# Turning every block by TensorE instead of by DMA in a linear-attention and 1.58-bit feed-forward layer

**Trace summary.** One profiled execution on the slowest core, in us unless ns is written; L12 is line 12 of the kernel. 1 busy time (PEld: TensorE's weight loads), 2 busy tenths in 40 slices (PEclk: granted clock), 3 DMA queues, 4 the chain that ended last, 5 costly groups with the idle time before them and its releaser, 6 DMA issues.

```text
span 1888.4 us, 38795 instructions; the slowest of 8 cores (1872.1 to 1888.4 us)
## 1 busy us (share of the span) xinstructions
PE 1656.1 (88%) x12452; PEld 930.0 (49%) x12548; DVE 1295.3 (69%) x2127; ACT 1035.7 (55%) x1559; POOL 591.5 (31%) x334
## 2 busy tenths in 40 slices
PE   0268888888888888975999999999999999999997
PEld 0246666666666666652444444444444444444443
DVE  3257678888777789773767676767676666767673
ACT  1356666666666666653545454645455555554542
POOL 2025555444554544551121212121212121212120
PEclk9579999999999999897999999999999999999999
DMA  5988887777887687755435353534344443444342
GB/s 151 328 214 185 183 204 174 183 179 175 205 207 183 166 199 182 169 124 162 110 93 117 90 112 91 117 90 112 93 109 97 105 101 101 101 101 101 101 101 56
DMA packets 380426, 267.69 MB, mean 142 GB/s; under 512 B 323456, under 2 KB 323584, under 8 KB 380096
## 3 DMA queue, kind: packets, MB, share of 16 engines
q1 hardware_dynamic: 375552, 256.67, 56.0%
q0 software_dynamic: 4672, 8.52, 1.5%
HBM read 143.35 MB, written 44.04 MB: 99 GB/s over the span
## 4 chain that ended last, share of the span: by engine, by line
PE 64%; DMA 12%; issue 8%; DVE 7%; ACT 5%; SPq 3%; POOL 1%; ACTq 0%; DVEq 0%; POOLq 0%
PE PY L702 24%; PE PH L693 23%; DMA scr_g<-GO 6%; PE PYW L727 6%; PE PB L540 6%; PE PA L540 4%; DVE X L757 1%; ACT WST L1115 1%; DMA B2BC<-b 1%; DVE W2Q L827 1%; DMA W1Q<-Wq 1%; ACT WI L1123 1%; DMA WST<-w2t 1%; SPq L341 1%; DVE PX L932 1%
## 5 line engine op out<-in xcount | busy, mean ns | idle before, releaser
L693 PE MATMUL PH<-W1Q,XQF 128*128 128x512 fp8e4 x2048 | 454.7, 383 | 22.3 <-DVE HG L963 12.2
L702 PE MATMUL PY<-W2Q,HQF 128*128 128x512 fp8e4 x2048 | 455.0, 380 | 6.4 <-DMA HQF<-HQB 6.4
L693 PEld LDWEIGHTS PH<-W1Q,XQF 128*128 128x128 bf16 x2048 | 201.8, 99 | 270.0 <-issue 33.4
L702 PEld LDWEIGHTS PY<-W2Q,HQF 128*128 128x128 bf16 x2048 | 200.9, 98 | 250.2 <-issue 10.2
L522 POOL TENSOR_TENSOR XB<-XRES,B2BC 128x1024 f32<-128x1024 f32 x32 | 75.0, 2343 | 764.9 <-DVE RES L1039 764.9
L1241 ACT ACT_TABLE_LOAD x32 | 41.1, 1283 | 290.6 <-DVE HG L963 290.6
L963 DVE SCALAR_TENSOR_TENSOR HG<-PH,A1ALL,B1BC 128x1024 f32<-128x1024 f32 x128 | 163.1, 1275 | 24.5 <-DMA B2BC<-b 20.7
L532 PE MATMUL PA<-XNT,WK 128*128 128x128 bf16 x2048 | 121.8, 221 | 48.7 <-ACT WK L1135 44.7
L1256 ACT ACTIVATE HQI<-HG,QS 128x1024 int8<-128x1024 f32 x128 | 136.5, 1136 | 45.7 <-DVE QS L1027 45.7
L1241 ACT ACTIVATE HG<-HG 128x1024 f32<-128x1024 f32 x128 | 134.7, 1053 | 46.7 <-DVE HG L963 46.4
L970 DVE TENSOR_REDUCE HMX<-HG 128x1 f32<-128x1024 f32 x128 | 155.5, 1214 | 6.1 <-ACT HG L1241 1.8
(11 more groups left out here) (164 smaller groups left out, 2478.6 us busy)
## 6 DMA issues: line engine op xcount, KB each, us to landing
WST<-w1t SPq DMA_DIRECT2D x64, 512.0 KB, 4.4
WST<-w2t SPq DMA_DIRECT2D x64, 512.0 KB, 4.4
X<-x SPq DMA_DIRECT2D x32, 512.0 KB, 6.2
XRES<-x SPq DMA_DIRECT2D x32, 512.0 KB, 4.7
y<-YOUT SPq DMA_DIRECT2D x32, 512.0 KB, 2.7
scr_xq<-XQI POOLq DMA_DIRECT2D x32, 256.0 KB, 2.4
QZ<-QT SPq DMA_DIRECT2D x64, 128.0 KB, 5.5
scr_g<-GO SPq DMA_DIRECT2D x32, 256.0 KB, 5.9
```

The costliest lines, as they stand in the source:

```text
L693: m = e.matmul(PH[pr % 2][:, ns * 512:(ns + 1) * 512], XQF[c % 2][:, kt, :], W1Q[:, lo:lo + 512], start=(kt == 0), stop=(kt == 7))
L702: m = e.matmul(PY[:, ns * 512:(ns + 1) * 512], HQF[:, kt, :], W2Q[:, kt * E + ns * 512: kt * E + (ns + 1) * 512], start=(kt == 0), stop=(k ...
```

**Old kernel.**

- time, median of 3 runs: 1898.87 us (1894.48 to 2080.8)
- profiled execution: time, span: 1889.92 us, 1888.4 us
- TensorE busy, whole span: 1656.1 us (88%)
- VectorE, ScalarE, GpSimd busy: 69%, 55%, 31%
- TensorE and VectorE busy in 125 to 500 us (attention): 327.49 and 294.41 of 375 us
- TensorE and VectorE busy in 900 to 1850 us (feed-forward): 948.42 and 651.96 of 950 us
- mean busy share of the DMA engines in these two stretches: 0.81 and 0.42

**Reference program.**

```python
# x: (8, 4096, 1024); 16 heads of 64; feed-forward width 4096
xn = layernorm(x)
q = l2norm(xn @ Wq); k = l2norm(xn @ Wk); v = xn @ Wv          # per head
alpha = exp(-exp(A_log) * softplus(xn @ Wa + dt_bias))
cum = cumsum(log(alpha + 1e-8), axis=time)
scores = (q @ k.T) * tril(exp(cum_i - cum_j))
att = rmsnorm_per_head(scores @ v) * rms_w
att = (att * silu(xn @ Wg)) @ Wo
def bitlinear(x, w, b):                   # both operands rounded
    xr = rmsnorm(x)
    s = 127 / clip(max|xr| per row, 1e-5)
    xq = clip(round(xr * s), -128, 127) / s
    m = clip(mean|w|, 1e-5); wq = clip(round(w / m), -1, 1) * m
    return xq @ wq.T + b
y = x + att + bitlinear(gelu(bitlinear(xn, w1, b1)), w2, b2)
```

**Patch.** All DMA transposes become TensorE transposes (a matmul with the identity) into halves of PSUM tiles that are in use otherwise, and copies by VectorE or ScalarE bring them to SBUF. The first pass keeps mean and 1/deviation of every row. Centring, row maximum, and rounding move into the second pass, where x is read once for them and for the residual. On ScalarE the decay logs come ahead of the copy of the attention output; VP has two buffers and is made an iteration earlier. The four projections are loaded first into 16 slots and cast as the first block needs them; Wo follows in iterations 1 to 4, and the rounding of w1 and w2 moves by one iteration. The biases are loaded before the barrier, and the barrier waits move behind the first products of the second pass.

```diff
+    PAT, PBT = PA[:].bitcast(BF16)[:, 1024:2048], PB[:].bitcast(BF16)[:, 1024:2048]
+    PTT = PT[:].bitcast(BF16)[:, 256:512]
+    PYT = [PYW[:].bitcast(BF16)[:, i * 1024:(i + 1) * 1024] for i in range(2)]
...
+        def load_p(n):
+            k, i = n // 8, n % 8
+            if k >= 2:
+                e.wait_ge(s_cast[i % 2], 4 * (k - 2) + i // 2 + 1)
+            dw = W4[k][0] if k < 4 else dWo
+            e.dma_start(out=slot(n), in_=dw[i * 128:(i + 1) * 128, :]).then_inc(d_stg[n % 16], 16)
...
+            if c == NCH + 1:
+                e.wait_ge(s_g, NCH)
+                e.dma_start(out=B1BC[:], in_=dB1.broadcast_to([128, FF])).then_inc(d_bias, 16)
+                e.dma_start(out=B2BC[:], in_=dB2.broadcast_to([128, E])).then_inc(d_bias, 16)
...
+        def turn(dst, src, n, s):
+            for j in range(n):
+                m = e.transpose(dst[:, j * 128:(j + 1) * 128], src[:, j * 128:(j + 1) * 128], IDB[:])
             m.then_inc(s, 1)
...
+        def turn_quarter(b, q):
+            e.wait_ge(s_hqb, 4 * b + q + 1)
+            if q == 2:
+                e.wait_ge(s_hqfd, 2 * b + 1)
+            elif q == 3:
+                e.wait_ge(s_hqfa, 2 * b + 1)
+            elif b:
+                e.wait_ge(s_res, b)
+            turn(PYT[q % 2], HQB[:, q * 1024:(q + 1) * 1024], 8, s_t)
+
+        def turn_rows(c):
+            e.wait_ge(s_xqb, c + 1)
+            if c >= 2:
+                e.wait_ge(s_hqfa, 2 * (c - 1))
+            turn(PYT[1], XN, 8, s_tx)
...
-                for pr in range(4):
-                    hidden(c, pr)
-            if b >= 0:
-                if b == 0:
-                    e.wait_ge(d_wo, 16 * 8)
+                e.wait_ge(s_xnt, NCH + c + 1)
+            for q in range(4):
+                if c < NCH:
+                    hidden(c, q)
+                if b >= 0:
+                    turn_quarter(b, q)
+            if b < 0:
+                for n in ("dve", "act", "pool"):
+                    e.wait_ge(s_enda[n], 1)
+                turn_rows(1)
+            else:
                 if b:
                     e.wait_ge(s_yout, b)
                 quarter(b, 0)
+                e.wait_ge(s_atg, b + 1)
+                e.wait_ge(s_hqfd, 2 * b + 2)
+                turn(PYT[0], ATG, 8, s_t)
                 quarter(b, 1)
+                if c + 1 < NCH:
+                    turn_rows(c + 1)
                 quarter(b, 2)
...
+        def top(c):
+            rr = RRA[:, c:c + 1]
+            e.wait_ge(s_xm, c + 1)
+            bch.on(e.reduce_max(out=col["xmx"], in_=XM[:], axis=AX, apply_absolute_value=True))
...
+        def turned(c):
+            e.wait_ge(s_xq, c + 1)
+            e.wait_ge(s_tx, NCH + c)
+            e.tensor_copy(out=XN[:], in_=XQI[:]).then_inc(s_xqb, 1)
...
+        def evacuate(b, q):
+            e.wait_ge(s_t, 5 * b + q + 1)
+            if b:
+                e.wait_ge(s_py, 4 * (b - 1) + q + 1)
+            e.tensor_copy(out=HQF[:, q * 8:(q + 1) * 8, :].rearrange("p k t -> p (k t)"),
+                          in_=PYT[0]).then_inc(s_hqfd, 1)
...
             if not first:
                 cast(b, 2)
+                evacuate(b, 0)
                 cast(b, 3)
...
             if not last:
                 bias(c, 2)
+            if not first:
+                evacuate(b, 2)
+            if not last:
                 largest(c, 1)
                 bias(c, 3)
+                if c + 1 < NCH:
+                    top(c + 1)
                 largest(c, 2)
...
                 power(c)
                 largest(c, 3)
-            if not last:
                 scales(c)
+                if c + 1 < NCH:
+                    turned(c + 1)
+            if not first:
+                evacuate_att(b)
+            if c + 1 < NCH:
+                rows(NCH + c + 1)
             if not first:
                 finish(b)
```

More of the change, by code:

```diff
@@ L79, in build_program @@
     W2Q = sb("W2Q", [128, 32 * E], F8)
-    SXI = sb("SXI", [128, NCH])
+    X = [sb("X%d" % i, [128, E]) for i in range(2)]
+    XN = sb("XN", [128, E], BF16)
+    XNT = [sb("XNT%d" % i, [128, 8, 128], BF16) for i in range(2)]
+    MV = sb("MV", [128, 2 * NCH])
+    RSA = sb("RSA", [128, NCH])
+    RRA = sb("RRA", [128, NCH])
+    NMA = sb("NMA", [128, NCH])
+    A1ALL = sb("A1ALL", [128, NCH])
+    IDB = sb("IDB", [128, 128], BF16)
     Q2E = sb("Q2E", [128, NCH * 16])
@@ L106, in build_program @@
     CL10 = sbA("CL10", [128, 1])
[L107 to L110, removed]
     ST6 = sbA("ST6", [128, 12])
-    MV = sbA("MV", [128, 2])
-    FC = {n: sbA("f_" + n, [128, 1])
-          for n in ("xmx", "lnv", "rs", "m2", "l2", "r2", "t1", "ru", "qx")}
+    LNV = sbA("LNV", [128, 1])
     KT = [sbA("KT%d" % i, [128, E], BF16) for i in range(2)]
@@ L120, in build_program @@
     VB = [sbA("VB%d" % i, [128, E], BF16) for i in range(2)]
-    VP = sbA("VP", [128, E], BF16)
+    VP = [sbA("VP%d" % i, [128, E], BF16) for i in range(2)]
     GO = sbA("GO", [128, E], BF16)
@@ L157, in build_program @@
     HG = sbB("HG", [128, FF])
+    DUMPB = sbB("DUMPB", [128, E], BF16)
+    HMX = sbB("HMX", [128, 4])
+    HSS = [sbB("HSS%d" % i, [128, 4]) for i in range(2)]
+    bcoln = ["xmx", "tx", "ru", "qx", "mxh", "ssh", "m2h", "sqm", "r2h", "t1", "rm2"]
+    BCOL = {n: sbB("b_" + n, [128, 1]) for n in bcoln}
+    QS2 = [sbB("QS2_%d" % i, [128, 1]) for i in range(2)]
+    A2 = [sbB("A2_%d" % i, [128, 1]) for i in range(2)]
+    WO = sbB("WO", [128, 8192], BF16)
     HQI = [sbB("HQI%d" % i, [128, FF], I8) for i in range(2)]
@@ L177, in build_program @@
     YOUT = [sbB("YOUT%d" % i, [128, E]) for i in range(2)]
[L178 to L186, removed]
+    PH0 = psB("PH0", [128, 1024])
     PY = psB("PY", [128, 1024])
+    PH = [PH0, psB("PH1", [128, 1024])]
     PYW = psB("PYW", [128, 1024])
     d_const, d_bias = sem("d_const"), sem("d_bias")
-    d_stg = [sem("d_stg%d" % i) for i in range(8)]
+    d_stg = [sem("d_stg%d" % i) for i in range(16)]
     d_wa, d_swo, d_wo = sem("d_wa"), sem("d_swo"), sem("d_wo")
-    d_x, d_xnt, d_lt, d_wst = sem2("d_x"), sem2("d_xnt"), sem2("d_lt"), sem2("d_wst")
-    d_qz, d_kz, d_sxq, d_sg, d_satt = (sem("d_qz"), sem("d_kz"), sem("d_sxq"),
-                                       sem("d_sg"), sem("d_satt"))
+    d_x, d_wst = sem2("d_x"), sem2("d_wst")
+    d_qz, d_sg, d_satt = sem("d_qz"), sem("d_sg"), sem("d_satt")
+    s_tx, s_xnt = sem("s_tx"), sem("s_xnt")
+    s_tk, s_kz, s_tl, s_lt = sem("s_tk"), sem("s_kz"), sem("s_tl"), sem("s_lt")
     s_cast = sem2("s_cast")
@@ L232, in build_program @@
     s_enda = {n: sem("s_enda_" + n) for n in ("pe", "act", "dve", "pool")}
[L235 to L240, removed]
+    d_atb, d_gbb, d_y = (sem2("d_" + n) for n in ("atb", "gbb", "y"))
+    s_t = sem("s_t")
+    s_hqfd = sem("s_hqfd")
+    s_hqfa = sem("s_hqfa")
+    s_atgf = sem("s_atgf")
+    s_xm, s_qx, s_xq, s_xqb = sem("s_xm"), sem("s_qx"), sem("s_xq"), sem("s_xqb")
     s_ph = sem("s_ph")
@@ L257, in build_program, with slot @@
     W4 = [(dWk, WK), (dWq, WQ), (dWv, WV), (dWg, WG)]
-    SLOT = W1Q[:].bitcast(F32)
+    SLOTA, SLOTB = W1Q[:].bitcast(F32), W2Q[:].bitcast(F32)
+    def slot(n):
+        half = SLOTB if (n // 8) % 2 else SLOTA
+        return half[:, (n % 8) * 1024:(n % 8 + 1) * 1024]
     WOB = W2Q[:].bitcast(BF16)
@@ L298, in load_w @@
             e.dma_start(out=WST[n % 2][:], in_=piece(n)[0]).then_inc(d_wst[n % 2], 16)
[L300 to L304, removed]
+        def load_p(n):
[4 more added lines that the diff above has]
+            e.dma_start(out=slot(n), in_=dw[i * 128:(i + 1) * 128, :]).then_inc(d_stg[n % 16], 16)
         load_x(0)
+        for n in range(8):
+            load_p(n)
+        for n in range(8, 16):
+            load_p(n)
         load_x(1)
[L308 to L330, removed]
+        for n in range(16, 32):
+            load_p(n)
         for i in range(NCH + 2):
             c, a, o = i, i - 1, i - 2
-            if c + 2 < NCH:
+            if c + 2 < NCH + 2:
                 load_x(c + 2)
@@ L356, in sp, with load_xb @@
                 e.dma_start(out=sAtt[o * C:(o + 1) * C, :], in_=GO[:]).then_inc(d_satt, 16)
-            if c + 1 < NCH:
-                turn_xn(c + 1)
-                load_w(4 * c + 4)
+            if c == 0:
+                e.wait_ge(s_wab, 1)
             if c < NCH:
[L361 to L376, removed]
+                load_w(4 * c)
+            if c < NCH:
+                load_w(4 * c + 1)
+            if c in (1, 2):
+                for n in range(28 + 4 * c, 32 + 4 * c):
+                    load_p(n)
+            if c in (3, 4):
+                for n in range(4 * c - 12, 4 * c - 8):
+                    e.wait_ge(s_wob, n + 1)
+                    e.dma_start(out=sWo[n * 128:(n + 1) * 128, :],
+                                in_=WOB[:, n * E:(n + 1) * E]).then_inc(d_swo, 16)
+        def load_xb(c):
+            e.wait_ge(s_xb, c - 1)
+            e.wait_ge(s_xm, c - 1)
```

(170 more changed lines are left out.)

310 lines of the change are left out of this document (152 added, 158 removed).

**Estimate beforehand.** The prediction took the feed-forward stage to be bound by TensorE, nearly always at work, plus its new wait for VectorE's cast: 1895 + 240 - 45 - 35 - 25 = 2030 us, lowered to 2005 us, 80% range 1900 to 2060 us.

**Effect.** Run time went up by 15.5%.

The changed kernel takes 2191.76 us (median; 2185.63 to 2345.82) against 1896.67 us before: ratio 1.1551, 95% interval 1.151 to 1.1592. The profiled execution spans 2189.3 us on its slowest core, 300.9 us more than the 1888.4 before. The longest run of each kernel (2345.82 and 2080.8 us) fell in a slower state, with one die's cores at a lower granted clock in the changed kernel's (0.80 instead of 0.93), and the ratio leaves both out.

A forecast was written before the change was run, and what follows sets the result against it.

The forecast's parts named there:

- The wait in the feed-forward stage: Feed-forward, between second and third quarter: TensorE, there near 22 us, waits about 5 us for VectorE's cast, ending near 27 us.
- The evacuations: Two copies out of PSUM put ahead of VectorE's scales in the feed-forward stage, about 1.25 us each.
- VectorE's idle time: Feed-forward stage: about 1.2 us of present idle time absorbs part of the work added ahead of the cast.
- The price of that wait: Feed-forward period grows from 31.1 to about 39 us; over 31 blocks 31 x 7.8 = 240 us more.
- The gains ahead of the feed-forward stage: Attention stage, start and biases together: 105 us of gains set against the feed-forward loss.
- early decay logs: Attention stage: most of TensorE's wait for s_la goes, less 1.1 us per block for 18 transposes; net gain about 45 us.
- the start: Before the loop: loading the projections first and no longer casting Wo ahead of it saves some 35 us.
- the biases: They arrive before the second stage, saving the 20.7 us wait for B2BC and a little more, say 25 us.
- the allowance for shorter evacuations: Evacuations may be shorter than counted, so the likeliest time was put at 2005 us, below the sum of 2030 us.

**Why the time went up, and where the prediction was right and wrong.**

**The main cause.** The kernel went from 1897 to 2192 us because in the feed-forward stage TensorE, which had nearly no idle time there, now waits for VectorE once per block. The time from one block to the next grew from 31.1 to 41.0 us; 297 of the 301 us lie in this stage, and 29 such steps of 9.9 us are 287 of them. The transposes of the next block's rows stand between the second and third quarter of the PY product. The cast that they need stands on VectorE behind all the scales of the block, and ends 26.3 us after VectorE's first cast, while TensorE is there at 22.0 us. By the trace the 9.9 us are made up of a wait of 135.3/29 = 4.7 us for that cast, six sets of eight transposes at 0.45 us = 2.7 us, about 1.9 us of lower clock after the wait, and 0.4 us of waiting for a copy by ScalarE; 0.2 us are left over. Two runs show that the wait and the clock behind it are the larger part. With the rows turned behind the third and fourth quarter (the fourth moved ahead of the attention product for it), the period fell to 37.1 us and the time to 2081.9 us. With 21 products more per block put into the wait, 4.7 us of added work, the time fell to 2132.4 us; a kernel bound by TensorE's work would have become slower.

**The wait in the feed-forward stage: right.** The prediction forecast that TensorE would wait for the cast of the next rows. Counted from VectorE's first cast, it gave 27 us for the end of that cast, 22 us for TensorE's arrival and 5 us for the wait; the trace shows 26.3, 22.0 and 4.6. The evacuations, the copies of turned blocks out of PSUM, were priced too high: it took 1.25 us from an fp32 eviction, but a copy of 1024 bf16 elements from PSUM took 0.68 us on VectorE and 0.99 us on ScalarE. The Trainium skill's page "VectorE: DVE Perf Modes", section "The perf-mode tier table", lets a copy from PSUM run at up to twice the base rate. The trace agrees, with 0.68 us against 1.23 us for an fp32 addition of the same length that reads PSUM. The two copies ahead of the cast added 1.2 us where 2.5 had been counted; that was partly made up, since VectorE's idle time absorbed only 0.6 us where 1.2 had been counted. So this part of the sum came close with two errors that partly cancel.

**The price of that wait: too low.** The prediction added 7.8 us per block, 240 us in all, and 9.9 us per block, 297 us in the stage, were measured. The missing term is the clock. In the kernel before, the granted clock is 1.00 (the 2.4 GHz level) from 930 to 1860 us; in the kernel after, it is 0.54 in the 4.7 us that follow the wait, so mostly at the 1.2 GHz level, and a quarter of the PY product takes 5.37 instead of 3.62 us there. The Trainium skill's page "TensorE: Matmul & The Clock Gate", section "What's actually happening", says that the lower clock is the default and that activity releases it; the trace agrees, since with the wait filled by other products the same quarter took 3.62 us and the granted clock stayed at 1.00. The lower clock behind the wait is worth 40.98 - 39.10 = 1.9 us per block, or 59 us of the time.

**The gains ahead of the feed-forward stage: wrong, and the largest miss.** The prediction counted 105 us of gain (45 for early decay logs, 35 for the start, 25 for the biases), of which 80 should have shown before the first product of the feed-forward stage. That product came 4.0 us later, at 864.1 instead of 860.1 us.

- The step that failed is "with the decay logs early most of that goes", said of 124.0 us for which TensorE waited for s_la, the decay logs. 80.4 us of it lie in the blocks behind the start, and a row names only the last step of a chain. Two earlier steps stood ahead of the logs in the kernel before: ScalarE waited 68.5 us for s_za, which VectorE makes, and 34.3 us for the gate's store, which must leave the single tile GO before the copy of the attention output, ahead of the logs in ScalarE's order, can write there. With the logs early as the only change to the kernel before, that kernel took 1877.7 us instead of 1896.0; 48.0 us of the wait stayed under s_la and 7.9 us came under GO, with the wait for s_za still at 68.3 us. That s_za holds up this rest is read from the waits and not tested. With a tile of its own for the attention output's store as the only change, it took 1860.8 us, and 50.3 us stayed.
- In the changed kernel TensorE no longer waits for s_la, but 62.2 us for the copy to GO and 35.0 us for the turned decay factors (LT). With a second tile for the output's store the time fell to 2111.0 us, and the feed-forward stage began at 784.8 us, 75.3 us earlier than in the kernel before. This is not the predicted 80 us held back by the store: with the second tile the kernel before starts that stage at 826.3 us, so beside it the change gains 41.5 us, and the second block is already 45.8 us ahead (76.0 against 121.8 us). Apart from the start, then, the first pass gained nothing on balance, even with the store out of the way. The store itself did not become faster when the DMA transposes went: its median from issue to landing is 6.2 us, 5.9 before.
- The start was gained and given back. The second block's K projection began at 77.3 instead of 123.3 us, 46 us earlier (35 were predicted). By the twelfth block, 344.9 against 347.5 us, nearly all of it was gone, because from the third block on they took 24 to 36 us instead of 21 to 26.
- The biases did arrive early, and the wait of 20.7 us for B2BC is gone. But the rounding of the first rows now stands in that place (VectorE from 856.05 to 863.70 us, with ScalarE in between), and the first bias addition came at 869.4 instead of 873.3 us: 4 us, not 25. TensorE then waits 12.7 us for the cast of the second rows, so the stretch from the first product to the first result takes 73.2 us instead of 64.9.

**The direction and the range.** Slower by over 2% was forecast with a chance of 0.73, and came. The time of 2192 us lies above the range of 1900 to 2060 us: 57 us because the feed-forward stage was priced too low, mostly by leaving out the clock, and about 109 us because 105 us of gain had been counted where the first part brought a loss of 4 us and the early biases nothing beside the 297 us. The rest of the distance to 2005 us is the allowance for shorter evacuations.

With LT copied ahead of the last ternary rounding, the changed kernel became 25 us slower (2217.1 us): the delay moved from LT, 35.0 us, to another small step behind the rounding, Q2E, 50.0 us, and the lower clock moved along with it.

Left open: how much of the wait for s_la in the kernel before goes when only the centring and the row maximum leave the first pass.

**What to carry to other kernels.**

When work moves onto an engine that already sets the pace, look not only at how long the work takes but at the point in the other engine's order that it will wait for; a stage without idle time has nothing to absorb that wait. Before counting a wait as gain, follow its chain one or two steps back to what the releaser itself waited for: here a store that had to land before a shared tile could be used again, and a small step that came late on another engine. And idle gaps of TensorE of 2.2 to 4.6 us had a second price here, the work at the lower clock behind them.

**What the runs showed of the hardware.**

- More work made a kernel faster: 21 products of 128x512 in a wait of 4.6 us per block took the time from 2191.8 to 2132.4 us, while TensorE's granted clock stayed at 1.00.
- Waits of 1.0 to 1.3 us in the kernel with the rows turned later left the granted clock at 1.00 over 940 to 2030 us; after waits of 2.2 us in the attention stage of the changed kernel the granted clock was 0.67 in the 5.1 us of the K projection, which took 5.2 instead of 3.7 us. When the copy to LT was moved, the K projection was back at 3.7 us, and the lower clock (0.50) stood behind the next wait, of 3.75 us.
- Eight transposes of 128x128 bf16 blocks in a row cost 0.45 us of TensorE at the full clock, so the transposes themselves, 2.7 us per block, were the smaller part of the loss.
